# Gated traces in the turns of the banded attention, logits as output columns, blended products on VectorE alone

**Profile.** How to read it: one execution, slowest core, us unless ns; L and a number is a source line. 1 busy time by engine, 2 the same in 40 slices (tenths; PEclk the granted TensorE clock), 3 DMA queues, 4 the chain that set the end, 5 groups by cost and what they waited for, 6 DMA issues and landing times.

```text
span 232.5 us, 5289 instructions
## 1 busy us (share of the span) xinstructions
PE 175.2 (75%) x1992; PEld 137.5 (59%) x1992; DVE 120.0 (52%) x362; ACT 101.9 (44%) x235; POOL 92.7 (40%) x142
## 2 busy tenths in 40 slices
PE   0789886878999998899998549949741006999990
PEld 0667655667776773356567257948631006999980
DVE  1376546496776450155534895397565001555530
ACT  2223462674755557545463507312482001555550
POOL 3281088047453370041311560080375730344452
PEclk9999999999999999999999959999965555999996
DMA  5651001994000000000009000000000329000000
GB/s 150 152 169 25 3 0 63 267 261 124 4 3 3 0 3 3 0 1 3 3 14 332 17 0 1 3 0 0 1 3 0 114 77 332 11 29 23 28 7 0
DMA packets 13638, 12.96 MB, mean 56 GB/s; under 512 B 2762, under 2 KB 11033, under 8 KB 13615
## 3 DMA queue, kind: packets, MB, share of 16 engines
q1 hardware_dynamic: 12454, 10.98, 16.6%
q0 software_dynamic: 864, 1.59, 2.0%
q10 hardware_dynamic: 296, 0.07, 0.1%
HBM read 9.06 MB, written 4.03 MB: 56 GB/s over the span
## 4 chain that ended last, share of the span: by engine, by line
PE 62%; DVE 17%; ACT 6%; issue 4%; DMA 4%; POOL 4%; ACTq 1%; DVEq 0%; POOLq 0%
PE ps L1102 7%; PE ps L728 6%; PE ps L1115 6%; PE ps L634 6%; PE ps L937 5%; PE ps L893 5%; DVE t_Qv L1541 4%; PE ps L629 4%; PE ps L869 3%; PE ps L856 3%; PE ps L640 3%; POOL z_dram L613 3%; PE ps L859 3%; PE ps L735 2%; DVE t_mx L1405 2%
## 5 line engine op out<-in xcount | busy, mean ns | idle before, releaser
L1327 ACT ACTIVATE t_vw_pad<-ps,t_b_tile 128x128 f32<-128x128 f32 x60 | 17.2, 368 | 32.6 <-PE ps L1102 32.6
L1169 ACT ACTIVATE t_P<-ps 128x512 f32<-128x512 f32 x32 | 17.4, 595 | 22.1 <-PE ps L760 22.1
L1405 DVE TENSOR_REDUCE t_mx<-ps 128x4 f32<-128x512 f32 x32 | 20.6, 685 | 12.1 <-PE ps L728 12.1
L618 POOL DMA_INDIRECT out_dram<-t_vw_pad,t_P x15 | 15.1, 1007 | 25.3 <-DVE t_vw_pad L1715 24.7
L937 PE MATMUL ps<-t_ema,t_Qv 128*128 128x128 f32 x128 | 17.1, 295 | 8.5 <-DVE t_Qv L1541 8.5
L937 PEld LDWEIGHTS ps<-t_ema,t_Qv 128*128 128x128 f32 x128 | 16.6, 209 | 10.0 <-DVE t_Qv L1541 9.2
L1182 ACT ACTIVATE t_P<-ps 128x512 f32<-128x512 f32 x32 | 16.5, 602 | 13.2 <-PE ps L859 13.2
L728 PE MATMUL ps<-t_Ks,t_Qv 32*128 32x128 f32 x256 | 19.6, 292 | 3.4 <-DVE t_mx L1405 1.4
L728 PEld LDWEIGHTS ps<-t_Ks,t_Qv 32*128 32x128 f32 x256 | 16.5, 194 | 7.0 <-issue 3.8
L1541 DVE SCALAR_TENSOR_TENSOR t_Qv<-t_prodT,t_mod,t_blend 128x128 f32<-128x128 f32 x48 | 19.4, 476 | 0.2
L735 PE MATMUL ps<-t_Qv,t_Ks 32*128 32x128 f32 x256 | 18.6, 283 | 0.0
(11 more groups left out here) (275 smaller groups left out, 404.1 us busy)
## 6 DMA issues: line engine op xcount, KB each, us to landing
t_Qw<-in_L_ffn_W_dram SPq DMA_DIRECT2D x1, 2048.0 KB, 10.5
z_dram<-t_empty_row SPq DMA_DIRECT2D x1, 1935.0 KB, 10.4
t_P<-z_dram SPq DMA_DIRECT2D x1, 1032.0 KB, 6.9
t_P<-z_dram SPq DMA_DIRECT2D x1, 645.0 KB, 4.4
t_rows<-in_fside_BxSxS_dram SPq DMA_DIRECT2D x2, 256.0 KB, 4.7
t_x_tok<-in_x_dram SPq DMA_DIRECT2D x2, 256.0 KB, 5.2
t_blend<-in_cond_dram SPq DMA_DIRECT2D x1, 512.0 KB, 4.0
t_P<-z_dram SPq DMA_DIRECT2D x1, 258.0 KB, 3.0
```

What stands on the lines that cost most here:

```text
L618: pool.indirect_dma_start(out=out.rearrange("b s c -> (b s) c"), out_offset=bass.IndirectOffsetOnAxis(zs[:, i, TOKEN:TOKEN + 1].bitcast(U3 ...
L1169: act.activation(P[:, u % NP, :], SCORE_BANKS[u % NM][:, :], ACT.Exp, scale=SCALE).then_inc(scores_read, 1)
L1327: m = act.activation(hsT[:, n % 2, cs], ps[n % 2][:, cs], ACT.Gelu, bias=b1_tile[:, n % 2, c:c + 1])
L1405: dve.tensor_reduce(mx[:, b, G * j:G * j + G], MAX_BANKS[u % NM][:, :].rearrange("p (g t) -> p g t", g=G), AX.X, ALU.max).then_inc(max_rea ...
```

**Starting point.**

| of the profiled execution | |
|---|---|
| its own time | 234.68 us |
| span of the trace | 232.5 us |
| TensorE matmul busy | 175.2 us (75%) |
| VectorE busy | 120.0 us (52%) |
| ScalarE busy | 101.9 us (44%) |
| GpSimd busy | 92.7 us (40%) |
| chain that ended last | TensorE 62%, VectorE 17%, ScalarE 6%, issue 4%, DMA 4%, GpSimd 4% |

**Task.**

```python
# x1 = x + layernorm(y + banded_attention(y))
ctx   = causal_ema(x1, tau_ctx)
wg    = sigmoid([x1, ctx] @ Wg.T + bg);  gated = x1 * wg
h1    = gelu(x1 @ Wn1.T + bn1)
mod   = 0.5 + sigmoid(h1 @ Wn2.T + bn2)                 # 8 columns
traces = [causal_ema(gated * mod[d], tau_raws[d]) for d in range(8)]
temporal = sum_d traces[d] * softmax(blend, axis=0)[d]
gate  = sigmoid(temporal @ Wtemp.T + btemp)
soma  = gelu(x1 @ Wsoma.T + bsoma)
z     = layernorm((soma * gate) @ Wout.T) * gamma + beta
logits = z @ Wr + br                                    # 8 experts, argmax
out   = x1 + gate_prob * expert[argmax](z)
```

**Modification.** The trace stage goes batch by batch inside the loop of turns: in turn `t` the banded attention's scores are those of batch w, its values and output those of w-1, the context, gate and hidden products those of w-2, the modulation and traces those of w-3, and the output product, norm and logits those of w-4. The loop has two turns more. The products of a batch's eight traces are all on VectorE. `Wout` and the router's folded weights stand side by side, so that one product gives a batch's raw output and its raw logits (136 columns); the transposes of the raw output fall away. `z` is normalised by VectorE batch by batch. The transposes of the trace weights move ahead of the first banded batch, into banks 0 to 2. The bias of the modulation becomes a row of ones in `h1T`.

```diff
-        TURNS = WINDOW_AT + NB + 2
+        LAG_OUT, LAG_GATES, LAG_TRACES, LAG_RESULT = 1, 2, 3, 4
+        TURNS = WINDOW_AT + NB + LAG_RESULT
...
 # TensorE, in each turn
+                w = window_batch(t, 0)
+                if w is not None:
+                    window_scores(w)
+                w = window_batch(t, LAG_TRACES)
+                if w is not None:
+                    modulation(w)
+                w = window_batch(t, 0)
+                if w is not None:
+                    window_masks(w)
...
+                if t == HAND[0] + 1:
+                    trace_weights()
+                    small_weights()
                     weights_window_out()
+                if t == HAND[0] + 2:
+                    router_job()
+                if t == HAND[0] + 3:
+                    router_product()
+                w = window_batch(t, LAG_RESULT)
+                if w is not None:
+                    output_gate(w)
+                w = window_batch(t, LAG_GATES)
+                if w is not None:
+                    input_turned(w)
                 if t == HAND[1]:
                     project_window(1)
+                w = window_batch(t, LAG_OUT)
+                if w is not None:
+                    window_values(w)
+                w = window_batch(t, LAG_RESULT)
+                if w is not None:
+                    output_of(w)
+                w = window_batch(t, LAG_OUT)
+                if w is not None:
+                    window_out(w)
+                w = window_batch(t, LAG_GATES)
+                if w is not None:
+                    input_gate(w)
+                    hidden_and_soma(w)
+                if t == HAND[1]:
                     project_window_v(1)
...
+                w = window_batch(t, LAG_TRACES)
+                if w is not None:
+                    traces(w)
...
 # ScalarE, in each turn
+                w = window_batch(t, LAG_TRACES)
+                if w is not None:
+                    mod_sigmoid(w)
                 if t == HAND[0]:
                     window_projections(0)
+                w = window_batch(t, 0)
+                if w is not None:
+                    window_weights(w, range(2))
+                w = window_batch(t, LAG_RESULT)
+                if w is not None:
+                    output_gate(w)
+                w = window_batch(t, LAG_GATES)
+                if w is not None:
+                    input_turned(w)
+                w = window_batch(t, 0)
+                if w is not None:
+                    window_weights(w, range(2, G))
                 if t == HAND[1]:
                     window_projections(1)
+                w = window_batch(t, LAG_RESULT)
+                if w is not None:
+                    output_evac(w)
+                w = window_batch(t, LAG_GATES)
+                if w is not None:
+                    hidden_and_soma(w)          # two Gelu
+                    gate_sigmoid(w)
+                w = window_batch(t, LAG_TRACES)
+                if w is not None:
+                    traces_evac(w)
...
 # VectorE, in each turn
+                w = window_batch(t, LAG_TRACES)
+                if w is not None:
+                    modulate(w)
+                    blended(w, range(0, 3))
+                w = window_batch(t, LAG_RESULT)
+                if w is not None:
+                    gated_soma(w)
+                w = window_batch(t, LAG_TRACES)
+                if w is not None:
+                    blended(w, range(3, ND))
...
+                w = window_batch(t, LAG_OUT)
                 if w is not None:
                     window_evac(w)
+                w = window_batch(t, LAG_RESULT)
+                if w is not None:
+                    statistics_z(w)
+                w = window_batch(t, LAG_OUT)
                 if w is not None:
                     residual(w)
+                w = window_batch(t, LAG_GATES)
+                if w is not None:
+                    gate_sums(w)
...
+                w = window_batch(t, LAG_OUT)
                 if w is not None:
                     add_norm(w)
+                w = window_batch(t, LAG_GATES)
+                if w is not None:
+                    gated_inputs(w)
+                w = window_batch(t, LAG_RESULT)
+                if w is not None:
+                    m = logits(w)
+                    if w == NB - 1:
+                        link(m)
+                    else:
+                        norm_z(w)
...
+            def traces(b):
+                name = f"tr_{b}"
+                pe.wait_ge(blend_vector, b + 1)
                 job_wait_free(pe, name)
+                for d in range(ND):
+                    m = pe.matmul(bank_of(name)[:, 0:T], Gb[:, b % NG, d, :], ema[:, 1 + d, :], start=(d == 0),
+                                  stop=(d == ND - 1))
```

More of the change, by code:

```diff
@@ L189, in fused_layer @@
         Gb = q_room[:, 0:NG * ND * D].rearrange("p (k d c) -> p k d c", k=NG, d=ND)
-        gateT, h1T, oT = (v_room[:, i * NT:(i + 1) * NT] for i in range(3))
-        h1T = h1T[0:NH1]
-        o_raw = cut3(v_room, 3 * NT, NB, D)
+        gateT, h1T = (v_room[:, i * NT:(i + 1) * NT] for i in range(2))
+        h1T = h1T[0:NH1 + 1]
+        OW = D + NE
+        o_raw = cut3(v_room, 2 * NT, NB, OW)
         zs = cut3(p_room, 0, TILES, ROW)
@@ L251, in fused_layer @@
                 order += [("bw", 2), ("hq_0", 0), ("hk_0", 1), ("hv_0", 2)]
-            if t == WINDOW_AT + 1:
-                order += [("wO", 6)]
-            if t == HAND[1]:
[L255 to L268, removed]
+            order += {HAND[0] + 1: [("wC1", 0), ("wC2", 1), ("wO", 2)], HAND[0] + 2: [("wR", 6)],
+                      HAND[0] + 3: [("wR2", 6)]}.get(t, [])
+            w = window_batch(t, LAG_OUT)
+            if w is not None:
+                order += [(f"wval_{w}", 4 + w % 2), (f"y_{w}", 4 + w % 2)]
+        later = []
+        for t in range(WINDOW_AT + LAG_GATES, TURNS):
+            named = lambda lag, *names: [f"{n}_{window_batch(t, lag)}" for n in names if window_batch(t, lag) is not None]
+            later += named(LAG_TRACES, "mod") + named(LAG_RESULT, "tg") + named(LAG_GATES, "x1c")
+            if t == HAND[1]:
+                later += ["hq_1", "hk_1"]
+            later += named(LAG_RESULT, "o") + named(LAG_GATES, "gate", "h1s")
+            if t == HAND[1]:
+                later += ["hv_1"]
+            later += named(LAG_TRACES, "tr")
+        order += [(name, 6 + n % 2) for n, name in enumerate(later + ["rank"])]
         job = {}
@@ L351, in fused_layer @@
         piece = lambda buf, p: buf[..., PIECES[p][0] * T:(PIECES[p][-1] + 1) * T]
-        tokens_of = lambda batches: slice(batches[0] * T, (batches[-1] + 1) * T)
+        batch = lambda buf, b: buf[..., b * T:(b + 1) * T]
         cut = lambda buf, half: buf[:, half * HT:half * HT + HT]
@@ L567, in _ @@
                 .then_inc(token_no, 1)
[L568 to L605, removed]
+            job_wait_full(pool, f"val_{NB - 1}")
+            pool.wait_ge(token_no, 1)
+            pool.memset(h1T[NH1:NH1 + 1, :], 1.0).then_inc(h1_ones, 1)
+            pool.wait_ge(h1_ones, 1)
+            def inverse_std(b, found, done):
+                pool.wait_ge(found, b + 1)
+                link(pool.tensor_scalar(rstd[:, b:b + 1], mv[:, b, 1:2], EPS, None, ALU.add))
+                pool.tensor_tensor(rstd[:, b:b + 1], rstd[:, b:b + 1], mhalf[:, b:b + 1], ALU.pow).then_inc(done, 1)
@@ L607, in _ @@
+            for t in range(WINDOW_AT + LAG_OUT, TURNS):
+                if t == HAND[1]:
+                    window_queries(1)
+                b = window_batch(t, LAG_OUT)
+                if b is not None:
+                    inverse_std(b, mv_ready, rstd_ready)
+                b = window_batch(t, LAG_RESULT)
+                if b is not None:
+                    inverse_std(b, mv2_ready, rstd2_ready)
             pool.wait_ge(slot_ready, 1)
             pool.wait_ge(gate_ready, 1)
-            pool.wait_ge(z_ready, 2)
+            pool.wait_ge(z_ready, NB)
@@ L848, in window_scores @@
                 if w == 0:
-                    job_wait_read(pe, "hv_0")
+                    for name in ("wC1", "wC2", "wO"):
+                        job_wait_read(pe, name)
                     pe.wait_ge(scores_read, UNITS)
-                    pe.wait_ge(band_ready, 1)
                 else:
@@ L929, in traces @@
-            def traces(b):
-                pe.wait_ge(blend_vector, b + 1)
-                pe.wait_ge(blend_pool, b + 1)
-                if b == 0:
[L933 to L936, removed]
-                    m = pe.matmul(ps[group][:, i * T:(i + 1) * T], Gb[:, b % NG, d, :],
-                                  ema[:, 1 + d, :], start=(d == 0), stop=(d == ND - 1))
-                m.then_inc(blend_used, 1)
@@ new lines, in input_gate, with hidden_and_soma @@
+            def input_gate(b):
+                name = f"gate_{b}"
+                job_wait_read(pe, f"x1c_{b}")
+                job_wait_free(pe, name)
```

(177 more changed lines are left out.)

217 lines of the change are left out of this document (45 added, 172 removed).

**Forecast.** A serial stretch from banded attention to the scatter sets the end. Turns, drain and hand-over take 65.5 us against 68.9 (3.4 saved), small operations after the logits save 2.1, transposed logits about 1: 228.5 us, range 221 to 237.

**After the run.** The edit cost 4.2% of the run time.

The changed kernel took 243.36 us (median of 4 runs, 241.46 to 245.03) against 235.84 us for the kernel before beside it: a ratio of 1.0422, 95% interval 1.0224 to 1.0620. It is slower. Ratios and their intervals compare each kernel's faster executions, medians take in all of them. The profiled execution took 245.03 us, its span is 243.3 us against 232.5 us, 10.8 us more.

What follows compares the result with a forecast made beforehand.

Steps and rivals of the forecast that it cites:

- The sum: From the fourth banded batch's scores to the logits: full turns, draining turns and hand-over together 65.5 us against 68.9, 3.4 us saved.
- The hand-over, 2 us: Where cross attention passes to banded attention: 2 us for weights and batch 0.
- Five turns at 8.5 us, 42.5 us: Turns with banded scores and trace work: three engines near 7.3 us, handing to each other, make 8.5 us each, 42.5 in all.
- TensorE's share: TensorE's work in a full turn: old turn about 3.7 us, traces 1.8 and small products about 1.8, together 7.3 us.
- the small products: TensorE's small products, added to each turn with the moved trace work: about 1.8 us a turn.
- Draining turns of 6.5, 5.5, 5 and 4 us, 21 us: The four turns after the last scores, emptying the pipeline: 6.5, 5.5, 5 and 4 us, 21 us in all.
- Blended products near 0.3 us when GpSimd keeps away: VectorE makes all eight blended products of a batch in the turns: near 0.3 us each, 2.4 us a batch.
- The router's 2.1 us: After the logits, three small operations of 0.86 to 1.09 us fall to about 0.25 us without GpSimd's norm: 2.1 us saved.
- The 1 us for the transposed logits that fall away: At the logits, the transposed logits were put at about 1 us of the saving.
- The strongest way to the other side: In turns and drain: hand-offs chain with exposed table swaps, turns 10 us or more, 12 us lost, 240 us; slower had 0.18.

**Why the prediction was wrong.**

The main cause: the trace work was moved into turns in which TensorE had no idle time, and the new order made TensorE wait for more than it took away. In the kernel before TensorE was busy 21.04 of 21.07 us of the banded turns from the fourth batch on; with the trace work a full turn takes 8.97 us instead of about 4, of which TensorE works 8.25 us. The wait that the change was made against, for the blended products, fell from 8.5 to 0.8 us, but 7.5 us of waiting for the copy of the banded values and 3.5 us for the product of gate and soma came in its place. From the first projection of the banded attention to the logits TensorE had been idle 13.5 and busy 79.1 of 92.6 us; it is now idle 19.3 and busy 89.3 of 108.7 us. The lower clock is part of that, in this one execution: in a variant of the changed kernel whose trace shows a mean clock of 0.98 the stretch took 99.75 us with TensorE busy 82.44 us, which is still 17.3 us of idle time and more work than before.

In parts, the stretch behind the last scores fell only from 53.2 to 36.9 us, since the batches in flight have to drain, and what lies ahead of them grew by 32.4 us. With everything of the change but the turns the kernel took 0.9905 of the time before (0.9796 to 1.0014), with the turns 1.0422 (1.0224 to 1.0620). That the turns cost is shown by this; how the cost divides is read from traces of one execution each. From the first projection to the scatter four variants with the turns took 104.9 to 107.0 us and the changed kernel's own profile 113.8, against 99.9 before.

The sum foresaw 65.5 us from the fourth batch's scores to the logits, with 2 us of it for the hand-over from the cross attention. Point by point:

- The hand-over, 2 us: it was 10.4 us (34.07 against 23.66 us from the first projection to the fourth batch's scores). This is the term that was missed most. The first batch's gates and norm sit in the same in-order queues as the last two attention batches, and the clock fell there. With thrown-away products that kept the clock up the stretch took 31.4 us, with the attention batches put back in front 28.6 us, still 5 us more than before.
- Five turns at 8.5 us, 42.5 us: they took 46.9 us (109.60 to 156.50), one of 11.0, three of 8.97 and one of 8.94 us. TensorE's share had been put at 7.3 us and was 8.25, as the small products took 2.6 us where 1.8 had been put (8.25 less 3.71 for the old turn and 1.95 for the traces); the 0.73 us on top is one wait for VectorE.
- Draining turns of 6.5, 5.5, 5 and 4 us, 21 us: they took 27.7 us (156.50 to 184.21). A draining turn holds less work and is hardly shorter, 8.2, 7.7 and 7.5 us with TensorE busy 6.6, 6.1 and 5.1 us, part of that at the lower clock. Its steps follow each other through three engines for one batch: in the third TensorE waits 1.09 us for the product of gate and soma and 0.81 us for blended products, both VectorE's.
- The step that failed behind these: the forecast saw that the moved work adds to TensorE's work in a turn, but it never set the idle time that could be filled against the new waits. The old turns had 0.03 us of idle time in 21; what there was to gain lay behind them, and the new hand-over and drain, put at 23 us together, took 38.1 us (10.4 and 27.7).
- Blended products near 0.3 us when GpSimd keeps away: right, 0.28 us (2.19 us for eight). With them alone moved the kernel took 231.5 against 237.7 us, and TensorE's wait for them fell from 8.5 to 4.0 us. The Trainium skill, "SBUF — State Buffer", section "SBUF: two separate sides", says that a VectorE operation with two operands in SBUF and a GpSimd operation that reads SBUF exclude each other; the trace agrees, 0.74 us a product beside GpSimd and 0.28 us alone.
- The router's 2.1 us, from small VectorE operations without GpSimd beside them: right, 7.05 to 4.88 us. The 1 us for the transposed logits that fall away is shown by no run.
- The strongest way to the other side, table swaps exposed in the hand-offs and turns of 10 us: the side was right, the mechanism was not. With the swaps taken away a full turn took the same 8.97 us; outside the full turns they cost some 3.5 us, an estimate from traces with and without them.

The Trainium skill, "ScalarE: Activation LUTs", section "What ACT_TABLE_LOAD costs", puts a switch at 1.28 us of load and 1.38 us of drain. Here the load took 1.28 us, and the next activation started 0.01 us after its end (load 128.33 to 129.61, Sigmoid at 129.62 us), so that no drain is seen here, and the measurement decides.

**What to carry to other kernels.**

Before work is moved into another stage, read there how busy the engine is that the work needs most: if it is full, the work adds its whole length, and only idle time elsewhere can pay for it. Set that against the waits that the new order brings, and against the fill and the drain of the new pipeline; with eight batches and a row of five stages, four of twelve turns were full. Where a change has several parts, run the small ones alone: here moving the products to VectorE gained by itself, and it was hidden under the loss of the turns.

**What the runs showed of the hardware.**

The start of the kernel takes another time in every execution: in eight traces with the same instructions of TensorE up to there, the first projection began between 75.5 and 83.8 us. Part of it is seen in the first row scores, 16 matmuls, which took 2.08 us in the kernel before and 1.16 us in the changed one, while the column of the granted clock showed 1.00 in both. In three traces the first two such groups took 1.16 us each, and the projection began at 75.5 to 76.5 us; in the five others one or both took longer, and it began at 78.6 us or later. A single span can so be several us off, and parts of a trace are better compared from a mark inside.

In the turns the granted clock fell to 0.50 (1.2 GHz) after TensorE had stood for 2.13 us, in two executions of that order out of two; with 9 products of the identity in that wait, and in another order with a wait of 0.59 us there, it stayed at 1.00.
